# Coupled sweep of a graph kernel: the products of the rank one-hot move from ScalarE to VectorE

## The diff under test

VectorE makes the two products itself, one instruction for all 25 tiles each, right behind the rank one-hot. The numbers they multiply by, `src1` and `dst1`, are now written to and read from a PSUM bank. ScalarE's 50 scaled copies per round are gone, and so is one memset ahead of the loop.

```diff
+        src1, dst1_flat = numbers_ps[:, 3 * P:3 * P + STILES], numbers_ps[:, 3 * P + STILES:3 * P + 2 * STILES]
+        dst1 = dst1_flat.rearrange("p (b t) -> p b t", t=TILES)
...
-        src_f, src_row, src1 = (sb(n, [P, STILES]) for n in ("src_f", "src_row", "src1"))
+        src_f, src_row = (sb(n, [P, STILES]) for n in ("src_f", "src_row"))
-        dst1 = sb("dst1", [P, SUPER, TILES])
...
-                def numbers_at_rank(g):
-                    act.wait_ge(rank_ready, g + 1)
-                    dst1_flat = dst1[:, :, :].rearrange("p b t -> p (b t)")
-                    for t in range(STILES):
-                        nc.scalar.activation(at[:, t, 0, :], at_rank[:, t, :], ACT.Copy, scale=src1[:, t:t + 1])
-                        last = nc.scalar.activation(at[:, t, 1, :], at_rank[:, t, :], ACT.Copy,
-                                                    scale=dst1_flat[:, t:t + 1])
-                    last.then_inc(at_ready, 1)
...
                     for s in range(2):
                         harmonics(g + 1, s)
-                    numbers_at_rank(g)
...
                     dve.tensor_tensor(at_rank[:, :, :], k["from0"][:, None, 0:CAP].broadcast_to(tiles),
                                       rank[:, :, None].broadcast_to(tiles), ALU.is_equal).then_inc(rank_ready, 1)
+                    dve.wait_ge(rank_ready, g + 1)
+                    dve.tensor_tensor(at[:, :, 0, :], at_rank[:, :, :], src1[:, :, None].broadcast_to(tiles), ALU.mult)
+                    dve.tensor_tensor(at[:, :, 1, :], at_rank[:, :, :], dst1_flat[:, :, None].broadcast_to(tiles), ALU.mult)\
+                       .then_inc(at_ready, 1)
```

More of the change, by code:

```diff
@@ L828, in coupled_edges @@
         BEFORE = (3, 3, 2, 2, 5)
-        ONCE, STEPS = 5, 16
+        ONCE, STEPS = 4, 16
         with nc.Block() as block:
@@ L1011, in _ @@
                 dve.tensor_copy(same_bin[:, :], k["ident"][0:BINS, 0:BINS]).then_inc(step, 1)
-                dve.memset(src1[:, :], 0.0).then_inc(step, 1)
                 dve.wait_ge(made, 1)
@@ L1062, in ranks_of_super @@
                                       count_ps[:, None, :].broadcast_to([P, STILES, BINS]), ALU.mult).then_inc(step, 1)
-                    dve.tensor_tensor(dst1[:, :, :], k["local"][:, bass.ds(i * SUPER, SUPER), :],
+                    dve.tensor_tensor(dst1, k["local"][:, bass.ds(i * SUPER, SUPER), :],
                                       k["shift"][:, bass.ds(i, 1), :].rearrange("p o b -> p (o b)")[:, :, None]
                                       .broadcast_to([P, SUPER, TILES]), ALU.add).then_inc(step, 1)
-                    dve.tensor_scalar(src1[:, :], src_row[:, :], 1.0, None, ALU.add).then_inc(step, 1)
+                    dve.tensor_scalar(src1, src_row[:, :], 1.0, None, ALU.add).then_inc(step, 1)
                     dve.wait_ge(step, base + 10)
                     dve.tensor_reduce(ahead[:, :], picked[:, :, :], AX, ALU.add).then_inc(step, 1)
-                    dve.tensor_tensor(far[:, :], dst1[:, :, :].rearrange("p b t -> p (b t)"),
+                    dve.tensor_tensor(far[:, :], dst1_flat,
                                       k["widths"][:, bass.ds(i, 1)].broadcast_to([P, STILES]), ALU.is_gt).then_inc(step, 1)
```

## What the kernel has to compute

```python
def _L1_gnn_ref(node_irreps, edge_index, sh0, sh1, sh2, W):
    ...
    src = node_irreps[edge_index[0]]
    feats = {0: src[:, :M][:, :, None], 1: src[:, M:].reshape(E, M, 3)}
    sh = {0: sh0, 1: sh1, 2: sh2}
    ...
    for idx, (le, ln, lo) in enumerate(COMBOS):
        base = jnp.einsum('ijk,ei,emj->emk', CG[le, ln, lo], sh[le], feats[ln])
        msg[lo] = msg[lo] + jnp.einsum('io,eik->eok', W[idx], base)
    tgt = edge_index[1]
    agg0 = jax.ops.segment_sum(msg[0].reshape(E, M), tgt, num_segments=N)
    agg1 = jax.ops.segment_sum(msg[1].reshape(E, 3 * M), tgt, num_segments=N)
    return jnp.concatenate([agg0, agg1], axis=1)

x = _layernorm(x + _L0_gnn_ref(...))   # "weighted" in the kernel
x = _layernorm(x + _L1_gnn_ref(...))   # "coupled": the sweep that is changed
x = _layernorm(x + _L2_gnn_ref(...))   # "conv": works on the cells made below
x = _layernorm(x + _L3_gnn_ref(...))   # "weighted" again
```

## Baseline

| what | us |
|---|---|
| median of 3 runs | 18524.87 (18500.26 to 18529.75) |
| the profiled execution's own time | 18446.41 |
| its span in the trace | 18444.2 |
| VectorE busy | 12243.6 (66%) |
| ScalarE busy | 5900.5 (32%) |
| TensorE busy | 13502.4 (73%) |
| GpSimd busy | 9148.1 (50%) |

### One profiled run, no edit

One profiled execution on the slowest core, in us unless ns is written; L12 is line 12 of the kernel. 1 busy time (PEld: TensorE's weight loads), 2 busy tenths in 40 slices (PEclk: granted clock), 3 DMA queues, 4 the chain that ended last, 5 costly groups with the idle time before them and its releaser, 6 DMA issues. The chain is left out here.

```text
span 18444.2 us, 303347 instructions
## 1 busy us (share of the span) xinstructions
PE 13502.4 (73%) x89457; PEld 9862.2 (53%) x89457; DVE 12243.6 (66%) x24377; ACT 5900.5 (32%) x12980; POOL 9148.1 (50%) x9516
## 2 busy tenths in 40 slices
PE   6777777777656655655566699798777877778777
PEld 4455444544455555555555577676444444444445
DVE  6777777777655555555555569487666666666666
ACT  2222222222233333333333376475222222222223
POOL 5666666666455555555555200100555555555554
PEclk6655665566555555555555589598666666666665
DMA  1111111111100000111001165363000000000001
GB/s 36 23 23 23 23 23 23 23 23 23 21 14 14 14 14 14 15 14 14 14 14 15 41 220 197 121 227 129 13 13 13 14 13 13 13 13 13 13 14 14
DMA packets 1127468, 699.79 MB, mean 38 GB/s; under 512 B 853602, under 2 KB 1063245, under 8 KB 1126862
## 3 DMA queue, kind: packets, MB, share of 16 engines
q1 hardware_dynamic: 823208, 542.05, 10.3%
q0 software_dynamic: 304160, 156.34, 6.0%
HBM read 681.29 MB, written 16.07 MB: 38 GB/s over the span
## 5 line engine op out<-in xcount | busy, mean ns | idle before, releaser
L587 POOL DMA_INDIRECT weighted_rows<-x_after_convolved,weighted_idx x3140 | 3042.5, 969 | 2500.8 <-PE weighted_weights_ps L626 958.6
L615 PE MATMUL weighted_weights_ps<-weighted_w_out,weighted_hidden 64*128 64x256 f32 x10096 | 2566.0, 618 | 2284.6 <-issue 1526.3
L893 POOL DMA_INDIRECT coupled_rows<-x_after_weighted,coupled_idx x3125 | 2955.9, 946 | 2420.3 <-DMA coupled_sh<-in_sh 1487.7
L587 POOL DMA_INDIRECT weighted_rows<-in_x,weighted_idx x3140 | 3044.7, 970 | 1822.4 <-issue 861.6
L904 PE MATMUL coupled_win<-coupled_onehot,coupled_prod 128*125 128x64 f32 x12500 | 2590.7, 395 | 1093.9 <-DVE coupled_prod L1097 623.9
L615 PEld LDWEIGHTS weighted_weights_ps<-weighted_w_out,weighted_hidden 64*128 64x128 f32 x10096 | 1593.2, 297 | 3158.5 <-issue 3032.5
L904 PEld LDWEIGHTS coupled_win<-coupled_onehot,coupled_prod 128*125 128x125 f32 x12500 | 2516.3, 310 | 1147.4 <-DVE coupled_prod L1097 661.6
L626 PEld LDWEIGHTS weighted_weights_ps<-weighted_onehot,weighted_prod 128*128 128x128 f32 x12560 | 2252.0, 272 | 874.3 <-issue 845.5
L747 DVE TENSOR_TENSOR weighted_s_v<-weighted_weights_ps,weighted_rows 128x320 f32<-128x320 f32 x1256 | 614.8, 490 | 2906.0 <-remote 1748.6
L626 PE MATMUL weighted_weights_ps<-weighted_onehot,weighted_prod 128*128 128x64 f32 x12560 | 2463.8, 366 | 8.1 <-issue 5.1
L679 ACT ACTIVATE weighted_weights_ps<-weighted_seeds 128x1344 f32<-128x1344 f32 x1262 | 1628.5, 1291 | 2109.3 <-issue 1336.6
(11 more groups left out here) (230 smaller groups left out, 15544.0 us busy)
## 6 DMA issues: line engine op xcount, KB each, us to landing
cells_src<-cell_sources SPq DMA_DIRECT2D x496, 800.0 KB
weighted_feat<-in_ef SPq DMA_DIRECT2D x635, 80.0 KB
weighted_rows<-in_x,weighted_idx POOLq DMA_INDIRECT x3140
weighted_rows<-x_after_convolved,weighted_idx POOLq DMA_INDIRECT x3140
coupled_rows<-x_after_weighted,coupled_idx POOLq DMA_INDIRECT x3125
weighted_idx<-in_src_blocks SPq DMA_DIRECT2D x1264, 2.5 KB
weighted_sh<-in_sh SPq DMA_DIRECT2D x1264, 10.0 KB
coupled_sh<-in_sh SPq DMA_DIRECT2D x630, 22.5 KB
```

The source lines that it names most:

```text
L587: pool.indirect_dma_start(rows[s][:, t, :], None, table, bass.IndirectOffsetOnAxis(ap=idx[s][:, t:t + 1].bitcast(U32), axis=0))\
L615: pe.matmul(banks[bank][:, t * WPATHS:(t + 1) * WPATHS], hidden[slot][rows, at:at + P], w_out[rows, :], start=False, stop=True, skip_group ...
L893: pool.indirect_dma_start(rows[s][:, t, :], None, table, bass.IndirectOffsetOnAxis(ap=idx[s][:, t:t + 1].bitcast(U32), axis=0))\
```

## Expected

The prediction took the coupled sweep's rounds to be paced by a loop through ScalarE. A gain of 4.3 us a round over 125 rounds, about 530 us, plus 90 us from shorter gaps gave 18525 - 620, 17900 us, range 17550 to 18080.

## Measured

Slower: a run takes 0.96% more time than it did.

The changed kernel takes 18655.95 us (median of 22 runs) and the kernel before 18485.86 us (22 runs): a ratio of 1.0096, with a 95% interval of 1.0076 to 1.0115. That is about 170 us more, where 620 us less was forecast.

What follows compares the result with a forecast made beforehand.

Steps and rivals of the forecast that it cites:

- The wait that was to be removed: Coupled sweep, VectorE ahead of the bin one-hot: 7.9 us a round, 913.7 us over 116 rounds, forecast to go whole.
- One round is paced by a loop through ScalarE: Coupled sweep: VectorE's rank one-hot, ScalarE's 50 scalings, TensorE's placing, then the next bin one-hot; a round takes 42.33 us.
- Placing should be done by the time VectorE is back: At VectorE's next bin one-hot: placing only has to follow the next block's scatter, so the 7.9 us wait goes.
- Two products cost 3.6 us: Added to VectorE each round: two products shaped like the 1821 ns rank one-hot, 3.6 us, all on the path.
- 50 fewer instructions shorten the gaps: VectorE's window-sum wait and ScalarE's issue gaps: fewer instructions gain another 1 us or so a round, counted as 90 us.
- GpSimd does not bind: The floor: 25 gathers at 946 ns plus 0.3 us issue need about 31 us a round, below the forecast 38 us.
- The counter-case: Products at half rate, 7.3 us, and 2 us wait left: round 1.4 us longer, about 18700 us; slower given 0.04.
- the sum: Per round of the coupled sweep: 7.9 us wait removed less 3.6 us products, 4.3 us gained, times 125 about 530 us.

## Afterwards

### Why the prediction was wrong

- **Main cause.** The wait that was to be removed was for the most part not made by ScalarE. While GpSimd issues gathers back to back, signals and instructions of the other engines come late: the signal of the placing (TensorE's matmuls, for which VectorE's bin one-hot waits) came 13.1 us after it in the changed kernel, and 0.01 us after it when GpSimd gathered once per block in place of five times. VectorE's idle time per round was 18.7 us before and 18.2 us after, and 3.1 us of new VectorE work stand on top of it (24.4 to 27.6 us busy, by the rounds counted from 5400 to 9000 us), so a round of the sweep went from 43.2 to 45.8 us.
- **"One round is paced by a loop through ScalarE": this step failed.** ScalarE's 50 instructions stood in the loop, but the slow stretch has to be waited out in any case. With the products left out on both engines the kernel was still 0.77% slower than the one with ScalarE's 50 instructions (1.0077, 1.0051 to 1.0102). The trace of the kernel before said as much: in the round with the wait of 15.41 us ScalarE's last copy ended 1.2 us before the wait began, and of the 7.9 us that VectorE waited a round on average, 5.2 us came after the placing's last matmul. The prediction read the row with 7.9 us of "remote" wait as the price of the work that ran meanwhile, though "remote" named no releaser.
- **"Placing should be done by the time VectorE is back": nearly true of the work, false of its signal.** In one round of the changed kernel's trace the placing ended at 7015.6 us, 2 us after VectorE was ready, and VectorE started at 7028.92 us. The wait at the bin one-hot went from 7.9 to 15.4 us a round, where it was forecast to vanish.
- **"Two products cost 3.6 us": right.** They took 1821 and 1814 ns.
- **"50 fewer instructions shorten the gaps" (a gain of 90 us in the forecast): wrong.** In the stretch from 4800 to 10000 us TensorE's issue waits at the scatter went from 449.9 to 1606.9 us. The slow stretch changed its place: before, it lengthened ScalarE's 50 copies from 12.0 to over 15 us in 103 of 125 rounds, and after the change it falls on TensorE's scatter and on the placing's signal.
- **"GpSimd does not bind": right of its own time, wrong of its effect.** It has idle time left in every round, and yet a fifth of its gathers made a round 30.5 us in place of 43.2 in the kernel before.
- **The counter-case** (products at half the rate and a wait of 2 us left, about 18700 us) named the right side and nearly the time, but by luck: the products ran at full rate.
- **Even without the lateness the sum was wrong.** With one gather per block the change made a round 2.0 us longer (30.5 to 32.5 us) in the profiles: only 1.5 us of wait could be had back for 3.4 us of added work, while ScalarE's 50 instructions had run beside the next three blocks that VectorE does in any case. The times of the whole kernels, 17037.33 us without the change and 17065.71 us with it, differ by less than their intervals.
- **Moving the wait does not remove it.** With the placing put earlier on TensorE the kernel was 2.7% slower than the kernel before (1.0272); there ScalarE waited up to 26.2 us for another signal of TensorE. With GpSimd made to pause until the placing was copied out, the placing's signal was prompt and TensorE's scatter was slow in its place, and the ratio stayed at 1.0103.
- **A stall at the loop's jump is not what the trace shows.** TensorE's loop and its jump are the same with one gather per block, and there its scatter no longer waits for "issue". From 5200 to 9000 us no packet of the queues that the profile calls "instruction" (q8 and q14) is in the trace, in the kernel before, in the changed kernel or in the changed kernel with one gather. The Trainium skill, "Runtime: NRT & Kernel Launch", section "Instruction fetch mechanics", says that a taken branch whose target lies outside the loaded pages stalls the engine for a fetch; the trace shows no such fetch in this stretch.
- **Open.** Which path the gathers hold up is not shown: the runs tell that fewer gathers remove the lateness, not whether GpSimd's issuing or the transfers themselves cause it. The longer rounds would make 2.6 x 125 = 325 us; the times differ by 170 us. In the profiles the last weighted sweep, whose code was not changed, was about 74 us shorter after the change (5448 and 5374 us from its first to its last gather), and why was not tried. Over all the kernels profiled here it took from 5072 us (with the pause) to 5670 us (with the placing put earlier). So a ratio of whole kernels as near to 1 as here has a part of this in it, and the coupled sweep's own length (from its first to its last gather) says more of the change: 5372.6 us before, 5714.9 us after, and 5601.1 us with no products at all.

### What to carry to other kernels

When an engine waits and the profile cannot name the releaser, look at when the awaited work ended: if the signal lags the work, taking out an engine of that chain may give nothing back. Look too whether that engine was still at work when the wait began. Before moving work from an idle engine to a busy one, run the kernel with the work left out altogether; here that run alone was 0.77% slower than the kernel before and would have settled it. In a loop with long runs of indirect gathers, a step that seems slow may be covered by a stretch in which nothing else could have gone faster.

### What the runs showed of the hardware that was not expected

- In runs of back-to-back gathers (one each 1.25 us) TensorE's matmuls were issued some 0.7 us or a multiple of it apart (7017.50, 7018.22, 7019.63, 7021.77 us), in place of about 0.2 us (40 of them in 8.66 us from 7004.27 us on, in the same round). In the kernel before, ScalarE's copies came at such steps too (7160.88, 7162.97 us). In the changed kernel the signal of the placing came 13.1 us late on average, and about 2.9 us after the last gather of the run.
- The stretch was not there from the first gather: in two of the rounds shown it began 8.5 and 10 us into a run (gathers from 7007.50 us on, slow matmuls from 7017.50 us in the changed kernel; 7001.59 and 7010.08 us with the pause).
- With one gather per block the kernel before took 0.9148 of its time with five, although GpSimd had idle time in both.
- The kernel before took 18485.86, 18615.17 and 17855.21 us as a median on three occasions, a spread of 4%. Only ratios taken on one occasion can be compared at the 1% that is at stake here.
